# A Mamba block between two quantised FFNs: the third stage of the last block in four lanes, and three pair additions per channel tile instead of four

### What does this kernel compute?

```python
x = x + 0.5 * ffn(layernorm(x))      # weights and activations quantised in blocks of 32 to a 6-bit grid
x = x + mamba(layernorm(x))
x = x + 0.5 * ffn(layernorm(x))      # the same FFN weights

def ffn(x):
    return (dequant(mx_quantize(x)) @ dequant(mx_quantize(weight)).T) + bias

def mamba(x):
    x_proj, z = split(rmsnorm(x, norm_w) @ W_in)
    xc = silu(causal_depthwise_conv(x_proj) + conv_b)
    dt, B, C = xc @ W_x                       # 1 + 16 + 16 columns
    dt = softplus(dt * w_dt + b_dt)
    h[t] = exp(dt * A) * h[t-1] + dt * B * xc # for each of 1024 channels and 16 states
    y = sum_over_states(h * C) + xc * D
    return (y * silu(z)) @ W_out + x
```

### What was edited?

First, a pair at position 5 of channel tiles 3 to 6 is no longer added on GpSimd: three pair additions remain in each of these channel tiles, and TensorE sums the two halves of that pair with two matmuls, one slot earlier than before.

Second, the round of slots behind the last block's scan is replaced by a `finish` of each engine. The last block's third stage runs there in four lanes, one per tile of 128 steps, each with its own buffers, columns, semaphores and PSUM bank (`post_bank`, `xb`, `pre_bank` and one bank of `hs`). The out-projections of lanes 1 and 2 are summed during the last block's scan, channel tile by channel tile as the gate hands it over; lane 0's follow from slot 44 on, when `post_bank` is free, and the first three channel tiles of lane 3 come in the last slot. After the last gate TensorE adds the last channel tile to lanes 0 to 2 and the other five to lane 3. The residual tiles are loaded during the last block as well.

```diff
@@ -67,8 +67,8 @@
 SOFTPLUS = {0: (1,), 1: (2,), 2: (3,), 3: (4,)}
 ADD_Q, U_Q, DECAY_Q = 4, 5, 6
 SUMS = [(-1,), (), (0, 1), (2,), (3,), (4,), (5,), (6,)]
-ADDED_SUMS = [(-1,), (), (0,), (1,), (2, 3), (4,), (), (5, 6)]
-ADDED = [m for m in range(3 * PAIRS, 7 * PAIRS) if m % PAIRS in (0, 1, 2, 5)]
+ADDED_SUMS = [(-1,), (), (0,), (1,), (2, 3), (4,), (5,), (6,)]
+ADDED = [m for m in range(3 * PAIRS, 7 * PAIRS) if m % PAIRS in (0, 1, 2)]
 GATE = 1
 SHARED = 4
 
@@ -84,6 +84,11 @@
 POST_MEAN, POST_SQUARES, POST_LN, POST_ROOT, POST_SHIFT = range(1, 6)
 MEAN2, SQUARES2, LN2, LN_RMS, ROOTS2, SHIFTS2, GAIN2, NORMED2, RMSED = range(1, 10)
 MID_ACT = RMSED
+L_RESIDUAL, L_ABSMAX, L_RSCALE, L_LAST = range(1, 5)
+L_MEAN, L_SQUARES, L_LN, L_ROOT, L_SHIFT, L_NORMED, L_EVACUATED = range(1, 8)
+L_SCALE, L_ROUNDED, L_DEQUANT, L_BIASED = range(1, 5)
+L_OUT, L_TRANS, L_FFN = range(1, 4)
+LANE_COLUMNS = 3 * NQ + 8
 CONV_STEPS = 3
 SP_STEPS = 4
 
@@ -138,6 +143,21 @@
         self.act = sem("mid_act")
 
 
+class Lane:
+
+
+    def __init__(self, sem, name, x, l, q8, qT, bank, columns):
+        self.x, self.l, self.q8, self.qT, self.bank = x, l, q8, qT, bank
+        self.amax, self.s, self.rs = (columns[:, i * NQ:(i + 1) * NQ] for i in range(3))
+        self.total, self.squares, self.minus_mean, self.ln_var, self.rstd, self.shift = (
+            columns[:, 3 * NQ + i:3 * NQ + i + 1] for i in range(6))
+        self.loaded = sem(f"{name}_loaded")
+        self.dve = sem(f"{name}_dve")
+        self.act = sem(f"{name}_act")
+        self.pool = sem(f"{name}_pool")
+        self.pe = sem(f"{name}_pe")
+
+
 def build(nc, x_d, norm_w_d, w_in_d, conv_w_d, conv_b_d, w_x_d, w_dt_d, b_dt_d, a_log_d, d_d, w_out_d,
           ffn_w_d, ffn_b_d, out_d):
     f32 = mybir.dt.float32
@@ -260,6 +280,14 @@
         out_proj = sem("out_proj")
         post_last = sem("post_last")
 
+        lane_x = (pre.x[0][:, :], pre.x[1][:, :], post.x[0][:, :], post.x[1][:, :])
+        lane_l = (pre.l[:, :], pre.q[:, :], post.l[:, :], conv_in[:, DCONV - 1:])
+        lane_qT = (pre.qT, post.qT, xnT[:, 0, :].rearrange("p (k c) -> p k c", c=P),
+                   xnT[:, 1, :].rearrange("p (k c) -> p k c", c=P))
+        lane_bank = (post.bank[:, :], xb[:, :], pre.bank[:, :], hs[:, 0, 0, :])
+        lanes = [Lane(sem, f"lane{j}", lane_x[j], lane_l[j], (pre.q8, post.q8)[j % 2], lane_qT[j], lane_bank[j],
+                      dt_raw[:, j * LANE_COLUMNS:(j + 1) * LANE_COLUMNS]) for j in range(TILES)]
+
         fills = pre_fills()
 
         def wait(eng, s, value):
@@ -292,7 +320,7 @@
 
 
 
-        def walk(slot):
+        def walk(slot, finish):
             def whole(b, par, scan=True, pre_on=True, ahead_on=True, post_on=True, first=0):
                 for m in range(first, SLOTS):
                     slot(b, par, m, scan, pre_on, ahead_on, post_on)
@@ -304,7 +332,7 @@
                 whole(b, b % B_SZ)
             whole(BLOCKS - 2, 2, ahead_on=False)
             whole(BLOCKS - 1, 3, pre_on=False, ahead_on=False)
-            whole(BLOCKS, 0, scan=False, pre_on=False, ahead_on=False)
+            finish()
 
         def pre_parts(b, par, m, pre_on, ahead_on):
 
@@ -397,6 +425,13 @@
             def slot(b, par, m, scan, pre_on, ahead_on, post_on):
                 if b == -2 and m == SLOTS - 6:
                     sp.dma_start(w_out[:, :, :], w_out_d.rearrange("(c p) n -> p c n", p=P)).then_inc(w_out_loaded, 16)
+                if b == BLOCKS - 1 and m in (5, 50):
+                    sp.wait_ge(mid.dve, BLOCKS * TILES * MID_DVE)
+                    sp.wait_ge(skip_stored, BLOCKS * TILES * 16)
+                    for j in ((0, 1) if m == 5 else (2, 3)):
+                        if j > 1:
+                            sp.wait_ge(out_stored[j % 2], (BLOCKS - 1) * TILES // 2 * 16)
+                        sp.dma_start(lanes[j].x, skip_d[(BLOCKS - 1) % SKIPS, j]).then_inc(lanes[j].loaded, 16)
                 if scan and m + SLOTS - LOAD_SLOT - 2 < PAIRS:
                     c_load(b, m + SLOTS - LOAD_SLOT - 2)
                 for part in pre_parts(b, par, m, pre_on, ahead_on):
@@ -404,7 +439,12 @@
                 if post_on:
                     post_part(b - 1, (par - 1) % B_SZ, m)
 
-            walk(slot)
+            def finish():
+                for j, lane in enumerate(lanes):
+                    sp.wait_ge(lane.dve, L_LAST)
+                    sp.dma_start(out_d[BLOCKS - 1, j * P:(j + 1) * P, :], lane.x).then_inc(out_stored[j % 2], 16)
+
+            walk(slot, finish)
             for i in range(2):
                 sp.wait_ge(out_stored[i], BLOCKS * TILES // 2 * 16)
 
@@ -551,7 +591,25 @@
                 if post_on:
                     post_part(b - 1, m)
 
-            walk(slot)
+            def finish():
+                pool.wait_ge(pre.pool, BLOCKS * TILES * FFN_POOL)
+                pool.wait_ge(post.pool, (BLOCKS - 1) * TILES * FFN_POOL)
+                for j, lane in enumerate(lanes):
+                    pool.wait_ge(lane.dve, L_ABSMAX)
+                    pool.tensor_scalar(lane.s, lane.amax, GRID_SCALE / FP6_MAX, GRID_SCALE * Q_EPS, ALU.mult, ALU.max)\
+                        .then_inc(lane.pool, 1)
+                    if j > 1:
+                        pool.wait_ge(lanes[j - 2].pool, L_DEQUANT)
+                    pool.wait_ge(lane.dve, L_RSCALE)
+                    pool.tensor_tensor(per_block(lane.q8), per_block(lane.l), spread(lane.rs), ALU.mult, saturate=False)\
+                        .then_inc(lane.pool, 1)
+                    pool.wait_ge(lane.pool, L_ROUNDED)
+                    pool.tensor_tensor(per_block(lane.l), per_block(lane.q8), spread(lane.s), ALU.mult)\
+                        .then_inc(lane.pool, 1)
+                    pool.wait_ge(lane.act, L_NORMED)
+                    pool.tensor_add(lane.x, lane.x, half_bias[:, :]).then_inc(lane.pool, 1)
+
+            walk(slot, finish)
 
 
         @block.scalar
@@ -824,7 +882,44 @@
                     if j is not None:
                         evacuate(post, (b - 1) * TILES + j)
 
-            walk(slot)
+            def lane_norm(lane):
+
+                act.wait_ge(lane.dve, L_RESIDUAL)
+                act.activation(lane.minus_mean, lane.total, ACT.Copy, scale=-1.0 / DM).then_inc(lane.act, 1)
+                act.wait_ge(lane.act, L_MEAN)
+                act.activation(lane.l, lane.x, ACT.Square, bias=lane.minus_mean, accum_out=lane.squares)\
+                    .then_inc(lane.act, 1)
+                act.wait_ge(lane.act, L_SQUARES)
+                act.activation(lane.ln_var, lane.squares, ACT.Ln, scale=1.0 / DM, bias=ln_eps[:, :]).then_inc(lane.act, 1)
+                act.wait_ge(lane.act, L_LN)
+                act.activation(lane.rstd, lane.ln_var, ACT.Exp, scale=-0.5).then_inc(lane.act, 1)
+                act.wait_ge(lane.act, L_ROOT)
+                act.activation(lane.shift, lane.minus_mean, ACT.Copy, scale=lane.rstd).then_inc(lane.act, 1)
+                act.wait_ge(lane.act, L_SHIFT)
+                act.activation(lane.l, lane.x, ACT.Identity, scale=lane.rstd, bias=lane.shift).then_inc(lane.act, 1)
+
+            def lane_evacuate(lane):
+
+                act.wait_ge(lane.pe, L_TRANS)
+                act.activation(lane.qT[:, :, :].rearrange("p k c -> p (k c)"), lane.bank, ACT.Copy)\
+                    .then_inc(lane.act, 1)
+
+            def finish():
+                act.wait_ge(softplus, BLOCKS * CH * SP_STEPS)
+                act.wait_ge(skip_stored, BLOCKS * TILES * 16)
+                act.wait_ge(pre.ffn, BLOCKS * TILES)
+                act.wait_ge(post.ffn, (BLOCKS - 1) * TILES)
+                act.wait_ge(conv_dve, BLOCKS * CH * CONV_STEPS)
+                act.wait_ge(params_stored, BLOCKS * 16)
+                act.wait_ge(first_b_stored, BLOCKS * 16)
+                act.wait_ge(in_proj, BLOCKS * 2 * CH)
+                for j in range(TILES + 2):
+                    if j < TILES:
+                        lane_norm(lanes[j])
+                    if j > 1:
+                        lane_evacuate(lanes[j - 2])
+
+            walk(slot, finish)
 
 
         @block.tensor
@@ -958,8 +1053,53 @@
                     post_part(b - 1, (par - 1) % B_SZ, m)
                 if q == GATE + 1:
                     sums()
-
-            walk(slot)
+                if b == BLOCKS - 1:
+                    last_block(m)
+
+            def lane_out(j, chunks):
+
+                for c in chunks:
+                    ins = pe.matmul(lanes[j].bank, zs[(BLOCKS - 1) % 2][:, c, j * P:(j + 1) * P], w_out[:, c, :],
+                                    start=c == 0, stop=c == CH - 1)
+                if CH - 1 in chunks:
+                    ins.then_inc(lanes[j].pe, 1)
+
+            def last_block(m):
+
+                k, q = divmod(m, PAIRS)
+                if q == GATE + 1 and k:
+                    pe.wait_ge(gate_dve, (BLOCKS - 1) * CH + k)
+                    pe.wait_ge(z_evacuated, BLOCKS * CH)
+                    lane_out(1, [k - 1])
```

(68 more changed lines are left out.)

### What does the profiler show before the change?

The page is one execution under the profiler, slowest core; times in us unless marked ns, Lnnn a source line. Parts: engine busy times, 40 slices in busy tenths (PEclk is TensorE's granted clock), DMA queues, the critical chain, the costliest instruction groups (busy, mean ns, idle before and its releaser), DMA issues. The chain is left out here.

```text
span 4354.3 us, 37245 instructions
## 1 busy us (share of the span) xinstructions
PE 3835.3 (88%) x8976; PEld 1614.3 (37%) x8976; DVE 4043.2 (93%) x3181; ACT 3123.5 (72%) x6935; POOL 3590.8 (82%) x2659
## 2 busy tenths in 40 slices
PE   5788998989899898998989899898989989899876
PEld 2233433434344343433434343343434434343322
DVE  2599999999999999999999999999999999999994
ACT  4677777777777777777777777777777777776562
POOL 1588888888888888988888888888888888888793
PEclk8899999999999999999999999999999999999989
DMA  2303012131311213022131311313021131301200
GB/s 75 117 27 110 30 43 103 39 107 37 101 41 41 100 42 114 30 67 74 44 105 38 109 33 38 102 44 110 32 82 59 46 100 41 110 30 39 82 15 15
DMA packets 126154, 279.92 MB, mean 64 GB/s; under 512 B 23392, under 2 KB 23392, under 8 KB 125936
## 3 DMA queue, kind: packets, MB, share of 16 engines
q1 hardware_dynamic: 125936, 277.54, 19.5%
HBM read 242.85 MB, written 34.64 MB: 64 GB/s over the span
## 5 line engine op out<-in xcount | busy, mean ns | idle before, releaser
L502 POOL TENSOR_TENSOR bx<-u,b_all 128x1024 f32<-128x1024 f32 x1024 | 2417.7, 2366 | 365.4 <-DVE hs L1137 334.1
L1137 DVE TENSOR_TENSOR_SCAN hs<-hs,bx 128x1024 f32<-128x1024 f32 x1024 | 2343.2, 2288 | 82.4 <-POOL bx L502 60.0
L887 PE MATMUL ys<-prod,ident 128*128 128x512 f32 x3584 | 1758.0, 622 | 285.6 <-DVE prod L1114 221.4
L692 ACT ACTIVATE hs<-dt,neg_a 128x512 f32<-128x512 f32 x2048 | 1331.7, 682 | 33.1
L1114 DVE TENSOR_TENSOR prod<-hs,c_all 128x1024 f32<-128x1024 f32 x1024 | 1245.2, 1216 | 15.9
L887 PEld LDWEIGHTS ys<-prod,ident 128*128 128x128 f32 x3584 | 670.7, 196 | 1220.8 <-issue 700.0
L688 ACT ACTIVATE states<-hs 128x2 f32<-128x2 f32 x1022 | 173.5, 170 | 971.1 <-DVE prod L1114 969.7
L850 PE MATMUL xb<-xnT,w_in 128*128 128x512 f32 x1024 | 469.5, 601 | 34.9 <-DVE xc_own L1042 30.2
L850 PE MATMUL pre_bank<-xnT,w_in 128*128 128x512 f32 x1024 | 462.4, 594 | 8.9 <-DVE xc_own L1042 7.4
L850 PE MATMUL post_bank<-w_out,zs 128*128 128x512 f32 x1024 | 460.1, 593 | 3.2 <-DVE post_x L1015 1.6
L542 POOL TENSOR_TENSOR prod<-prod 128x512 f32<-128x512 f32 x256 | 326.2, 1274 | 20.9 <-DVE prod L1114 20.7
(11 more groups left out here) (122 smaller groups left out, 3623.1 us busy)
## 6 DMA issues: line engine op xcount, KB each, us to landing
w_in<-in_L_attn_W_in SPq DMA_DIRECT2D x256, 256.0 KB, 2.6
b_all<-params_d SPq DMA_DIRECT2D x128, 512.0 KB, 5.7
c_all<-params_d SPq DMA_DIRECT2D x128, 512.0 KB, 4.9
pre_x<-in_L_attn_x SPq DMA_DIRECT2D x64, 256.0 KB, 2.9
skip_d<-pre_l SPq DMA_DIRECT2D x64, 256.0 KB, 2.0
post_x<-skip_d SPq DMA_DIRECT2D x64, 256.0 KB, 2.7
out_dram<-post_x SPq DMA_DIRECT2D x64, 256.0 KB, 2.0
dt_raw<-params_d SPq DMA_DIRECT2D x16, 256.0 KB, 3.2
```

The lines of the kernel that those rows point to most:

```text
L502: pool.tensor_tensor(bx[:, (m + 1) % 2, :, :], u[:, k % 2, :].rearrange("p (o t) -> p o t", o=1).to_broadcast((P, 2, BT)), b_all[:, 2 * q: ...
L692: act.activation(hs[:, n % RING, h, :], dt[:, k % 2, :], ACT.Exp, scale=neg_a[:, k, 2 * q + h:2 * q + h + 1]).then_inc(decay_ready, 1)
L887: ins = pe.matmul(ys[:, :], ident[:, :], prod[:, pair % PRODS, h, :], start=False, stop=i == PAIRS - 1 and (added or h == 1))
L1137: dve.tensor_tensor_scan(hs[:, m % RING, :, :].rearrange("p h t -> p (h t)"), hs[:, m % RING, :, :].rearrange("p h t -> p (h t)"), bx[:, m ...
```

### How fast was the old version?

| | |
|---|---|
| time, median of three runs | 4355.19 us (4354.5 to 4355.56) |
| profiled execution: time, span | 4356.04 us, 4354.3 us |
| VectorE (DVE) busy | 4043.2 us, 93% of the span |
| TensorE (PE) busy | 3835.3 us, 88% |
| GpSimd (POOL) busy | 3590.8 us, 82% |
| ScalarE (ACT) busy | 3123.5 us, 72% |
| 4283 to 4354 us, after the last product (71 us): DVE, PE, POOL, ACT busy | 10.04, 52.51, 14.37, 12.20 us |

### What did the forecast say?

The prediction took VectorE to set the pace until the last product, then 71 us of the last block's third stage, tile after tile. Tail 27 us and scans 5 us off: 4355 - 27 - 5 = 4323 us, range 4302 to 4343.

### Did it help?

The kernel now needs 1.1% less time.

The changed kernel takes 4308.25 us (four runs, 4306.75 to 4309.26), beside 4354.84 us for the kernel before: a ratio of 0.9890, 95% interval 0.9879 to 0.9902, 46.6 us less. The profiled execution spans 4306.1 us (4354.3 before). The prediction said 4323 us, 4302 to 4343.

A forecast was written before the change was run, and what follows sets the result against it.

The forecast's parts named there:

- The four tiles stood one behind the other at the end: Behind the last product: 71 us of third stage, tile after tile; 24 of 32 out-projection matmuls come off the path.
- The path up to the first FFN: Behind the last product: gate ends near 4287 us, lane 0's dequantised tile at 4295, 4300 with lane 1's transpose.
- Four FFNs in 24 us: In the tail: four FFNs of 3.7 to 6.7 us, about 5 on average, a microsecond around each, make 24 us.
- The scans 5 us shorter: In the 16 scans: VectorE's waits for GpSimd shrink by perhaps 20 us, those for sums grow by about 15.
- The way to a slower time: Channel tiles 3 to 6: gate waits 0.9 us x 64 = 58 us longer, ending near 4386 us; slower: 0.04.

The follow-up runs named there:

- the run with the lanes alone: The changed kernel with the fourth pair addition put back in channel tiles 3 to 6, lanes kept: 4323.52 us, ratio 0.9927.

### Why was the prediction right in direction and too small in size?

The time fell by 46.6 us, from 4354.8 to 4308.3 us, where 32 us were forecast, 4323 us with a range of 4302 to 4343. The main cause is the stretch behind the last product, where the last block's third stage runs: it went from 71.0 to 38.0 us, 33.0 us of the 48.2 us by which the profiled spans differ. It did so because 24 of the 32 out-projection matmuls were summed before (18.6 us) and the four tiles went in lanes of their own (14.4 us). The other 15.15 us come from the 16 scans, where GpSimd no longer holds up VectorE at two places of each block. The forecast was short by 6 us in the stretch at the end and by 10 us in the scans.

- **The four tiles stood one behind the other at the end, and the out-projections were the part to take off: right.** With the lanes kept but all 32 out-projection matmuls behind the last gate, the stretch is 56.6 us. So summing 24 of them beforehand is worth 18.6 us of the 33.0, close to the 20.6 us that 24 matmuls of 0.86 us take, and the lanes the other 14.4 us. How much of these 14.4 us is due to a bank for each tile and how much to the residual tiles loaded ahead was not separated. The price ahead of the end was small: 1.6 us in the last block's scan; in the whole time the early sums are worth 16.7 us.
- **The path up to the first FFN: right.** The prediction put lane 0's FFN 16.7 us behind the last product, by the late start of the last sums, one matmul, 7.2 us from residual to dequantised tile, and one round of GpSimd for lane 1. It started 17.5 us behind it (4268.15 to 4285.64).
- **Four FFNs in 24 us: the mis-sized term of the tail.** The prediction took 5 us for each, between the 3.7 and 6.7 us of the old tail, and a microsecond around each. From the start of the first to the end of the last it was 17.2 us: 15.7 us for the four FFNs instead of 20, and 1.5 us around them instead of 4. Only the first one, behind a wait of TensorE of 3.5 us, ran partly at the lower clock (granted clock 0.50 from 4286 to 4288.5 us, 5.36 us in all); once the lanes followed one another nearly without a gap, the other three took 3.44 or 3.45 us each at 1.00. In the old tail the four took 3.71, 5.41, 3.71 and 6.70 us, the two long ones at a granted clock of 0.66 and 0.54, and so their mean of 5 was no price for FFNs that follow one another. The Trainium skill, "TensorE: Matmul & The Clock Gate", section "What's actually happening", says that the gate has two states, 1.2 and 2.4 GHz, with the lower one as default and activity releasing it. The trace agrees: 0.50 (1.2 GHz) behind the wait, 0.83 as a mean of the next 2.5 us and 1.00 (2.4 GHz) from 4291 us on, while TensorE works on.
- **The scans 5 us shorter, as less waiting for GpSimd against more for TensorE: the right two terms, and too little credit for the first.** The waits of VectorE for GpSimd fell by 31.1 us (20 forecast), those of the gate for TensorE's sums rose by 17.8 us (15 forecast), between 500 and 4000 us; the last product came 15.15 us earlier. With the lanes kept and the fourth addition put back, the time was 4323.5 us, 15.3 us more, so this part belongs to the addition alone. The 20 and the 15 were guesses that no row gave; that their small difference pointed the right way is in part luck.
- **What the prediction did not see is that both terms belong to single slots.** A block has 64 slots, eight for each channel tile. The dropped addition helped where it stood ahead of the first `bx` of a new channel tile, in tiles 4 and 6 (1.1 us per block at each of the slots 40 and 56, the first of tiles 5 and 7, both gone): there a rounding and a dequantisation stood in the same row of GpSimd, as they didn't behind tile 5. TensorE's second matmul for the pair, one slot earlier, hurt at the gates of tiles 3 and 5 (0.87 and 0.38 us per block). With the fourth addition back in tiles 3 and 5 alone the kernel took 4288.3 us, 20.0 us below the changed one: the gain stayed and the cost went.
- **The way to a slower time, a gate that waits 0.9 us longer in each of four channel tiles of every block (58 us): taken to about a third.** The gate of tile 3 did wait one matmul longer, 0.87 us, and that of tile 5 0.38 us; those of tiles 4 and 6 waited for nothing. That is 1.25 us per block, 20 us in 16 blocks, which is what the run with the addition back in tiles 3 and 5 alone won back (20.0 us, 19.5 of them ahead of the last product); the gain at slots 40 and 56 was larger.

### What carries over to other kernels?

A stage that drains alone at the end of a kernel is priced by its chain: what of it can be summed earlier comes off nearly in full (18.6 us at the end for 20.6 us of matmuls here, 16.7 us of the whole time), as long as the last pieces, and the order in which an engine takes them, stay in view. When work is moved between two engines that both have room on average, look up at which slot each of them is waited for, and move it only in those slots: dropping the addition everywhere brought 15 us, dropping it where it delayed the scan brought 35 us (4323.5 to 4288.3 us). For the cost of TensorE's work in a new order, take the rows whose neighbours are as dense as the new ones will be, not a mean over rows with pauses between them.

### What had not been expected of the hardware

Nothing new in kind. In size: the same eight passes of an FFN took 3.44 us behind busy stretches and 5.36 us behind 3.5 us in which TensorE waited, so in this tail a pause cost nearly 2 us beyond its own length. The price varies: behind the same wait of 3.5 us the same FFN took 5.88 us in the run with the lanes alone and 4.69 us in the one with the addition back in tiles 3 and 5, and this accounts for most of the difference between their stretches at the end (38.4 and 37.3 us).
